# A four-layer kernel on one core: new order of the first and last steps, up product on 128 rows

### Which function is being tuned?

```python
# layer 0, expert e of 8: H = 256, I = 1024
h = gelu(x @ Wi[e] + bi[e]);  r = h @ Wo[e] + bo[e] + x;  x = layernorm(r) * gamma[e] + beta[e]
# layer 1: Af = A_grid * x (2 grids), Bf = B_grid * x (3 grids)
df = -(grad(Af0, rows) + grad(Af1, cols)) + 0.5 * (grad2(Bf0, rows) + grad2(Bf1, cols)
      + grad(grad(Bf2, cols), rows) + grad(grad(Bf2, rows), cols))
x = maximum(x + df * dt[b], 0)
# layer 2, one of three MLPs (c = 0, 1: two products; c = 2: three products)
x = layernorm(x + mlp_c(x)) * gamma + beta
# layer 3, adapter of width 64
h = gelu(x @ down_W.T + down_b);  h = h @ expert_W[i].T + expert_b[i] + domain_emb[i]
x = layernorm(h @ up_W.T + up_b + x) * gamma + beta
```

### Which lines change?

- Step 0 loads wi in four pieces, each with its own semaphore, and bi of batches 0 and 1 apart from wo; consts, rows and cols2 move from ScalarE's queue to later places in SyncE's.
- In steps 0 to 3 VectorE has an order of its own: the Euler step of batches 0 and 1 comes in the step of their stencil, and the bias of layer 0 for these two batches is added by VectorE, not by a DMA of GpSimd.
- All subtractions of the layer-2 weight split go to VectorE; their loads and ScalarE's part come a step earlier.
- Batches 0 and 1 no longer exchange edges.
- In step 4 `x3_transpose` of batch 0 comes behind `project`.
- `up_sb` gets a zero half for each s, so that the up product contracts over 128 rows.
- From batch 13 on (before: 14) layer 3's last normalisation is done by VectorE; GpSimd adds beta of batch 12 a step later; more warming products stand in the last three TensorE steps.

```diff
         def is_unexchanged(at):
-            return is_last(at)
+            return isinstance(at.n, int) and (at.n < EXCHANGED or at.n == B - 1)
...
# sync
                     if is_step(j, odd, 0):
-                        sp.dma_start(wo_sb[0][:, BI:], ...).then_inc(wi_ahead, 16)
-                        sp.dma_start(wi_sb[:, :, :I0 // 2], wi_e[:, :, :I0 // 2]).then_inc(wi_ahead, 16)
-                        sp.dma_start(wi_sb[:, :, I0 // 2:], wi_e[:, :, I0 // 2:]).then_inc(wi_loaded, 16)
+                        for c in range(CHUNKS):
+                            sp.dma_start(wi_sb[:, c], wi_e[:, c]).then_inc(first_wi[c], 16)
+                            if c == 0:
+                                sp.dma_start(wo_sb[0][:, BI:], ...).then_inc(first_bi, 16)
...
                     if is_step(j, odd, 1):
+                        sp.dma_start(wo_sb[1][:, BI:], ...).then_inc(first_bi, 16)
+                        load_x(At(0, 0, 0))
                         sp.dma_start(grid_sb[:], grids).then_inc(grids_loaded, 16)
+                    if is_step(j, odd, 2):
+                        layer2_raw_loads()
...
# gpsimd
-                for n, (buf, block, size) in enumerate(w2_raw[:W2_BY_POOL]):
-                    pool.wait_ge(w2_split_act, n + 1)
-                    nc.gpsimd.tensor_tensor(w2_lo[:, block:block + size, :], buf[:], ...)
...
                 if is_step(j, odd, B + 1):
...
                     inverse_deviation3(ln3)
-                    add_layer3_beta(ln3)
                     return
                 if is_step(j, odd, B + 2):
                     add_layer2_bias(l2)
                     inverse_deviation(2, l3)
+                    add_layer3_beta(At(j, odd, 6))
                     adapter_shift(l3)
                     add_layer2_beta(l3)
-                    mean3(ln3)
                     inverse_deviation3(ln3)
                     last_inverse_deviation2(l2)
...
# vector, step B + 2
                     layer3_residual(ln3)
                     hidden_low(l2)
+                    drained_centred(ln3)
                     layer2_statistics(l2)
+                    drained_scaled(ln3)
                     last_normalise2(l2)
-                    affine_beta3(ln3)
                     return
...
# vector, steps 0 to 3
+                    if ln0.on and not l2.on:
+                        scaled0(ln0)
+                        stencil_rows(ln0)
+                        stencil_rows_end(ln0)
+                        add_first_bias(l0)
+                        split(new, range(CHUNKS))
+                        column_factors()
+                        stencil_columns(ln0)
+                        euler_step(ln0)
+                        layer0_statistics(l0)
+                        centred0(l0)
+                        return
...
+                    split_layer2(0, W2_FIRST)
+                    x2_low(l2)
+                    scaled0(ln0)
+                    stencil_rows(ln0)
+                    stencil_rows_end(ln0)
+                    split_layer2(W2_FIRST, len(w2_raw))
+                    split(new, range(2))
+                    hidden_low(l2)
+                    split(new, range(2, CHUNKS))
+                    stencil_columns(ln0)
+                    euler_step(ln0)
+                    layer0_statistics(l0)
+                    centred0(l0)
+                    add_layer2_beta()
+                    return
...
# tensor
                 for s in range(ST):
-                    half = slice(s * A3, (s + 1) * A3)
-                    mm = nc.tensor.matmul(up_ps[:, s], hid2[half, :], up_sb[half, :], start=True, stop=True)
+                    mm = nc.tensor.matmul(up_ps[:, s], hid2[:], up_sb[:, s], start=True, stop=True)
...
                 if is_step(j, odd, B + 3):
-                    keep_warm(2)
+                    keep_warm(8)
                     x3_transpose(l3, norm2_last, ST)
-                    keep_warm(2)
+                    keep_warm(4)
                     down_product(l3)
+                    keep_warm(1)
                     expert_product(l3)
+                    keep_warm(1)
                     up_product(l3)
                     return
...
                 if is_step(j, odd, B + 1):
+                    keep_warm(5)
                     layer2_first(l2, c)
                     layer2_hidden(l2, c)
+                    keep_warm(5)
                     rows_of_stencil(ln0)
                     x3_transpose(l3, norm_act[2], ST * (l3.n + 1))
+                    keep_warm(4)
                     layer2_out(l2, c)
...
-                    keep_warm(4)
+                    keep_warm(8)
                     x3_transpose(l3, norm_act[2], ST * (l3.n + 1))
...
-                if l3.on:
+                if l3.on and not is_step(j, odd, 4):
                     x3_transpose(l3, norm_act[2], ST * (l3.n + 1))
+                if is_step(j, odd, 2):
+                    pe.wait_ge(consts_loaded, 16)
+                    rows_of_stencil(ln0)
...
+                if is_step(j, odd, 4):
+                    x3_transpose(l3, norm_act[2], ST * (l3.n + 1))
```

More of the change, by code:

```diff
@@ L94, in stencil_constants @@
     lo, hi = slice(0, P), slice(P, S)
+    assert not plus[P, hi].any() and not minus[P - 1, lo].any()
     own = [plus[hi, hi].copy(), minus[lo, lo].copy(), plus[hi, lo].copy(), minus[lo, hi].copy()]
-    assert not plus[P, hi].any() and not minus[P - 1, lo].any()
     plus[P, hi], minus[P - 1, lo] = minus[P - 1, hi], plus[P, lo]
@@ L149, in program @@
         x_sb = [sb(f"x_sb{i}", [P, ST, H]) for i in two]
-        rows0_sb = [sb(f"rows0_sb{i}", [P, 2, H]) for i in two]
+        rows0_sb = [sb(f"rows0_sb{i}", [P, 3, H]) for i in two]
         b2b_sb = [sb(f"b2b_sb{i}", [P, 2]) for i in two]
@@ L183, in program @@
         shift3 = sb("shift3", [P, 1])
[L186 to L191, removed]
+        w2_raw = [(hA, W1_NR, NA), (x3[0], W1_TSR, ST), (y[0], W1_SR, ST), (y[1], W1_SR + ST, ST),
+                  (x3[1], W2_TSR, ST), (r[3], W3_SR, ST)]
+        assert sum(size for _, _, size in w2_raw) == L2_BLOCKS
+        W2_FIRST = 4
         h_ps = ps("h_ps", [P, 4, S])
@@ L210, in program @@
         w2_raw_loaded, wi_loaded = sem("w2_raw_loaded"), sem("wi_loaded")
-        wi_ahead = sem("wi_ahead")
+        first_xT, first_bi, first_wi = sem("first_xT"), sem("first_bi"), [sem(f"first_wi{c}") for c in range(CHUNKS)]
+        small_loaded = sem("small_loaded")
         wo_loaded = [sem(f"wo_loaded{i}") for i in two]
@@ L281, in is_drained, with is_drained3 @@
             return isinstance(at.n, int) and at.n >= DRAIN
+        def is_drained3(at):
+            return isinstance(at.n, int) and at.n >= DRAIN3
         def pipeline(eng, step, last_lag, first_pair):
@@ L378, in step @@
                 if at.on and not is_unexchanged(at):
-                    wait(sp, edges_act, 2 * (at.n + 1))
+                    wait(sp, edges_act, 2 * (at.n + 1 - EXCHANGED))
                     passed()
@@ L443, in mean3 @@
             def mean3(at):
-                if not at.on or is_drained(at):
+                if not at.on or is_drained3(at):
                     return
@@ L472, in add_row @@
                                     accum_op=ALU.add).then_inc(signal, 16)
-            def split_layer2():
-                for n, (buf, block, size) in enumerate(w2_raw[:W2_BY_POOL]):
-                    pool.wait_ge(w2_split_act, n + 1)
-                    nc.gpsimd.tensor_tensor(w2_lo[:, block:block + size, :], buf[:],
-                                            w2_hi[:, block:block + size, :].bitcast(F32), ALU.subtract
-                                            ).then_inc(w2_split_step, 1)
             def add_layer0_bias(at):
-                if not at.on:
+                if not at.on or isinstance(at.n, int) and at.n < 2:
                     return
@@ L498, in add_layer2_beta @@
             def add_layer2_beta(at):
-                if not at.on or is_last(at) or is_before_drained(at):
+                if not at.on or is_beta_by_dve(at):
                     return
@@ L509, in add_layer3_beta @@
             def add_layer3_beta(at):
-                if not at.on or is_drained(at) or is_before_drained(at):
+                if not at.on or is_drained3(at):
                     return
@@ L562, in _, with split_layer2 @@
             nc.scalar.activation(gelu_ready[:], zero_sb[0:1, 0:1], ACT.Gelu)
[L563 to L569, removed]
+            act.dma_start(dt_sb[:], dt.partition_broadcast(P)).then_inc(small_loaded, 16)
+            act.dma_start(ends_sb[:], ends).then_inc(small_loaded, 16)
+            def split_layer2():
                 act.wait_ge(w2_raw_loaded, 16 * len(w2_raw))
-                for buf, block, size in w2_raw[parts]:
+                for buf, block, size in w2_raw:
                     nc.scalar.activation(w2_hi[:, block:block + size, :], buf[:], ACT.Copy).then_inc(w2_split_act, 1)
@@ L586, in split @@
                 for c in chunks:
[L587 to L590, removed]
```

(124 more changed lines are left out.)

169 lines of the change are left out of this document (85 added, 84 removed).

### Where does the old version spend its time?

How to read it: one execution, slowest core, us unless ns; L and a number is a source line. 1 busy time by engine, 2 the same in 40 slices (tenths; PEclk the granted TensorE clock), 3 DMA queues, 4 the chain that set the end, 5 groups by cost and what they waited for, 6 DMA issues and landing times.

```text
span 398.1 us, 8922 instructions
## 1 busy us (share of the span) xinstructions
PE 364.5 (92%) x2300; PEld 320.3 (80%) x2301; DVE 328.0 (82%) x746; ACT 243.8 (61%) x593; POOL 139.4 (35%) x230
## 2 busy tenths in 40 slices
PE   7898886999999899999999999999999999967581
PEld 6887776989898798989898989898988989846550
DVE  1379999999769998999994999999976958899283
ACT  1545291747649494949495585858582955646520
POOL 0100161323326262635261444444441614532420
PEclk9899996999999999999999999999999999999866
DMA  6896890939239594959593696969690943440501
GB/s 245 342 358 240 279 328 7 323 64 325 46 117 264 175 257 116 292 129 291 128 299 88 206 223 204 225 191 238 188 241 15 300 113 61 81 85 9 108 26 54
DMA packets 33502, 72.48 MB, mean 182 GB/s; under 512 B 9410, under 2 KB 12226, under 8 KB 29378
## 3 DMA queue, kind: packets, MB, share of 16 engines
q1 hardware_dynamic: 24258, 55.39, 39.8%
q0 software_dynamic: 8496, 15.47, 23.2%
q10 hardware_dynamic: 720, 1.26, 0.9%
HBM read 64.21 MB, written 4.19 MB: 172 GB/s over the span
## 4 chain that ended last, share of the span: by engine, by line
PE 71%; DVE 9%; ACT 3%; issue 2%; DMA 1%; POOL 1%; DVEq 0%; SPq 0%; ACTq 0%; POOLq 0%
PE o_ps L1192 21%; PE h_ps L1164 18%; PE l2o_ps L1164 8%; PE l2h_ps L1164 5%; PE l2h_ps L1242 4%; PE l_ps L1312 3%; PE l_ps L1313 3%; PE pair_ps L1206 3%; PE pair_ps L1279 2%; PE pair_ps L1294 2%; DMA p_plus<-edges 1%; DVE r L852 1%; PE pair_ps L1286 1%; ACT r L597 1%; DVE p_minus L1036 1%
## 5 line engine op out<-in xcount | busy, mean ns | idle before, releaser
L1192 PE MATMUL o_ps<-wo_sb,hT 128*128 128x256 f32 x512 | 116.6, 382 | 1.9 <-ACT hT L628 1.9
L1192 PEld LDWEIGHTS o_ps<-wo_sb,hT 128*128 128x128 f32 x512 | 95.0, 190 | 15.2 <-issue 2.3
L628 ACT ACTIVATE hT<-h_ps,wo_sb 128x256 f32<-128x256 f32 x128 | 52.0, 474 | 69.1 <-PE h_ps L1164 63.1
L1164 PE MATMUL h_ps<-xT_hi,wi_lo 128*128 128x256 f32 x256 | 73.8, 288 | 4.1 <-DVE wi_lo L968 2.8
L1164 PE MATMUL h_ps<-xT_hi,wi_hi 128*128 128x256 f32 x256 | 73.1, 285 | 0.0
L1164 PE MATMUL h_ps<-xT_lo,wi_hi 128*128 128x256 f32 x256 | 73.0, 285 | 0.0
L1164 PEld LDWEIGHTS h_ps<-xT_hi,wi_lo 128*128 128x128 f32 x256 | 49.7, 194 | 5.0 <-issue 4.4
L1164 PEld LDWEIGHTS h_ps<-xT_lo,wi_hi 128*128 128x128 f32 x256 | 49.8, 195 | 0.1
L1164 PEld LDWEIGHTS h_ps<-xT_hi,wi_hi 128*128 128x128 f32 x256 | 49.7, 194 | 0.0
L968 DVE TENSOR_TENSOR wi_lo<-wi_sb,wi_hi 128x512 fp32r<-128x512 f32 x64 | 41.1, 685 | 0.2 <-ACT wi_hi L590 0.2
L441 POOL TENSOR_TENSOR rstd<-mv,minus_half 128x2 f32<-128x2 f32 x16 | 11.4, 715 | 73.2 <-DVE mv L865 73.2
(11 more groups left out here) (151 smaller groups left out, 884.4 us busy)
## 6 DMA issues: line engine op xcount, KB each, us to landing
wo_sb<-in_wo SPq DMA_DIRECT2D x15, 1028.0 KB, 9.2
wi_sb<-in_wi SPq DMA_DIRECT2D x15, 1024.0 KB, 5.8
xT_sb<-in_xT SPq DMA_DIRECT2D x16, 256.0 KB, 2.8
x_sb<-in_x SPq DMA_DIRECT2D x16, 256.0 KB, 9.8
rows_sb<-in_rows SPq DMA_DIRECT2D x16, 256.0 KB, 11.2
x_sb<-in_bias POOLq DMA_DIRECT2D x16, 256.0 KB, 9.9
x<-in_bias POOLq DMA_DIRECT2D x16, 256.0 KB, 6.9
x<-beta_sb POOLq DMA_DIRECT2D x14, 256.0 KB, 3.3
```

The costliest lines, as they stand in the source:

```text
L628: nc.scalar.activation(hT[at.buf][:, it, :], h_ps[:, it % 4, :], ACT.Gelu, bias=wo_sb[at.buf][:, BI + it:BI + it + 1]).then_inc(h_act, 1)
L1164: mm = nc.tensor.matmul(target, lhs, rhs, start=(n == 0), stop=(n == len(passes) - 1))
L1192: mm = nc.tensor.matmul(o_ps[:, s, :], hT[at.buf][:, it, s * P:(s + 1) * P], wo_sb[at.buf][:, it * H:(it + 1) * H], start=(it == 0), stop= ...
```

### What were the times without the change?

| what | value |
|---|---|
| median of 3 runs | 399.18 us (397.8 to 400.12) |
| profiled execution | 399.79 us, span 398.1 us |
| busy PE / DVE / ACT / POOL | 364.5 / 328.0 / 243.8 / 139.4 us |
| mean granted TensorE clock | 0.967 |
| DVE busy in 30:40, 40:50, 50:60, 60:70 | 9.73, 9.69, 9.96, 9.47 us |
| PE busy in the same windows | 8.34, 8.52, 8.38, 7.01 us |
| PE busy in 80:90, 90:100, 100:110 | 10.00 us each |
| PE busy in 350:360, 360:370, 370:380, 380:390 | 6.25, 7.69, 5.52, 7.65 us |
| granted clock in 370:380, 380:390 | 0.83, 0.66 |
| first warming products | 1.67 to 9.49 us |
| first `hidden` product | 11.85 us |
| last layer-3 transposes start | 384.41 us |
| last VectorE operation starts | 393.08 us |

### Faster or slower?

Faster: a run takes 1.2% less time than it did.

The changed kernel took 394.28 us (median of 4 runs, 393.72 to 395.63) against 399.65 us (median of 4) for the kernel before: ratio 0.9881, 95% interval 0.9846 to 0.9916. It is faster by about 5.4 us; 9.7 us were forecast. The profiled execution took 394.52 us.

A forecast was written before the change was run, and what follows sets the result against it. The prediction took VectorE to set the pace up to step 4, full TensorE in the middle (about 20 us a step), an engine relay at the end. 399.2 - 5 (start) - 4.7 (end) = 389.5 us, range 385 to 394.

The forecast's parts named there:

- this cause: Last steps: GpSimd's reciprocal for batch 14 starts at 371.42, behind batch 12's beta row, though its statistics were ready about 366.7.
- the move of the next layer-2 output: Last steps: without the beta row ahead, this output ends near 374.6 instead of 378.9 us, partly by full clock.
- the start: Up to step 4: VectorE's seam into step 4 comes some 4 us sooner; with TensorE's savings, 5 us taken.
- Its terms for VectorE: Up to step 4: about 4.3 us back, 2.4 and 1.2 us added, unbroken run beginning about 2.3 us sooner.
- VectorE's slow stretch: Before step 4: VectorE operations slow while GpSimd ran layer-2 subtractions; dropping this gives about 4.3 us back.
- The end: Last steps, a relay of engines: earlier reciprocal and layer-2 output, warming products and full clock sum to 4.7 us saved.
- full clock behind the eight warming products: Last steps: eight warming products (3.4 us) hold the last transposes until about 380.8; full clock saves 1.1 us behind them.
- The up product: Up product on 128 rows: should cost 0.85 us instead of 0.63, given back by the product behind it; net nothing.
- The strongest counter-case: Early layer-2 loads delay batches 2 and 3, TensorE idles, low-clock warming blocks last products: 401 us; slower by over 0.5%: 0.04.

### Why was the prediction wrong?

The forecast was 389.5 us, with 385 to 394; the kernel took 394.28 us, faster as forecast but by 5.4 us instead of 9.7.

**The main cause of the measured gain** is one line of order on GpSimd. Before, the DMA that adds the beta row of batch 12 stood ahead of the bias and the reciprocal of batch 14 and made GpSimd wait for VectorE; the last relay of engines stood still behind it. With this line alone put back, the changed kernel took 399.41 us, ratio 1.0000 to the kernel before (0.9967 to 1.0033), and the reciprocal began at 369.67 instead of 365.74 us. That is 5.1 us for one line. It is about the whole gain only because the other parts nearly cancel: the new start is worth 2.6 us (396.28 us with all last steps as before, against 398.83 for the kernel before on that chip), and the added warming products cost 3.3 us (390.97 us with the old counts). The prediction named this cause and sized the move of the next layer-2 output at 4.3 us (378.9 to 374.6). Counted from the last `hidden` product it came out at 4.1 us: 46.72 us before, 42.66 us after (373.03 less 330.37). That part was right.

**The step that failed is the start: "as TensorE also gets two edge exchanges less and the Euler step earlier, I take 5 us".** In the traces it was 1.8 us (the last `hidden` product at 330.37 instead of 332.17 us; 1.6 to 3.1 over five kernels with this start), and 2.6 us by the medians just named. The sum itself was loose. Its terms for VectorE, 4.3 us back, 2.4 and 1.2 added, 2.3 from the earlier begin, give 3.0 us and not "some 4", and the last 1 us was put on two changes without a price for either. What came before that step held all the same: VectorE's slow stretch beside GpSimd's subtractions went (its 2.23 us were one operation on two columns, not two), and VectorE was at its first operation of step 4 (the scaling of layer 0, batch 2) at 67.54 us, where before it came at 71.02: 3.5 us sooner, forecast some 4.

The gain was lost on TensorE afterwards. Its order in step 4 puts the down product of batch 0 ahead of the layer-2 product of batch 1, and ScalarE made the operand of that down product only behind the split of batch 4. So TensorE waited 3.82 us. The down product still began 4.45 us sooner than before (79.22 for 83.67). But from 80 to 85 us the granted clock was 0.54: the first layer-2 product took 2.86 us where other steps show 1.43 to 1.63, and from the down product to the next `hidden` product it took 8.97 us without a wait (79.22 to 88.19), before 6.40 (83.67 to 90.07). These 2.6 us are most of what was missing, and the prediction had no term for them. A kernel with the same start and the same wait, whose clock came back sooner (0.79), took 7.81 us for that piece.

With ScalarE's two copies moved ahead of that split, and nothing else, the wait was 1.26 us, and that `hidden` product began at 85.77 us, 4.3 us ahead of before and 1.2 to 3.0 us ahead of the five kernels without the move. The kernel took 392.97 us, 1.3 us less, with intervals that overlap; so the place of the loss is shown by the traces, and its size at the end is not sharp. The prediction read VectorE's pace and took for granted that TensorE could follow it; it did not walk through the new order of ScalarE and TensorE in step 4.

The Trainium skill, page "TensorE: Matmul & The Clock Gate", section "What's actually happening", says that an idle TensorE falls back to 1.2 GHz and that activity releases it. These traces agree: both stretches at low clock told here (0.54 at 80 us, 0.66 at 375 us with the beta row put back) stand behind a TensorE wait (3.82 us; 2.15 and 0.71 us).

**The end was 3.8 us instead of 4.7** in the two traces. The last transposes began 3.0 us sooner, counted from the last `hidden` product, where 3.6 were forecast, and behind them 0.8 us were saved instead of 1.1. Two larger errors hide in these small ones. The order was worth more than forecast: with all warming products back at their old counts the stretch from the last `hidden` product to the end fell from 65.9 us to 59.4 us, 6.5 us; by the medians of two kernels that have the new start and the old counts and differ in the new order of the last steps alone it is 5.3 us (396.28 and 390.97). The added warming took back 2.7 us, and gave nothing: with the old counts and the new order the granted clock stayed at 1.00 through the last product, and that kernel took 390.97 us. The prediction counted full clock behind the eight warming products (1.1 us behind the last transposes); it was there without the added ones, by the shorter waits. Its statement that eight warming products hold the last transposes was right: they began 2.4 us behind the operation that frees them, and with two in place of eight the stretch was 2.0 us shorter (60.1 us, kernel 391.44 us).

**The up product** on 128 rows was forecast to change nothing, and it changed nothing: 0.86 + 1.42 us for it and the next product, before 0.63 + 1.60, and a loop step of 20.09 us for 20.12. It was not run by itself.

**The strongest counter-case**, early layer-2 loads that delay wi and wo, was seen in a small form. The load of wi of batch 2 took 11.26 us from issue to landing, where before no load of wi took over 8.0 us in the first 60 us, and VectorE stood idle 1.33 us at 33 us behind it. It did not turn the result.

### What carries over to other kernels?

Where an engine with a fixed order serves several batches, look in the drain for the instruction that waits for a late producer ahead of one whose input is long ready: moving one such line was worth 5.1 us here. When the engine that sets the pace is sped up, follow the next engine through the same step in its new order before the gain is booked; an operand made late on a third engine can eat it, and the slow clock behind the wait adds to the price (2.6 us here). Remove the wait first, and add warming products only where a low granted clock is left; on the last path they are work like any other.

### What did the runs show of the hardware?

- The low clock's price came on top of the wait's: with the beta row put back the reciprocal started 3.9 us later, but the stretch to the end was 4.9 us longer, and the layer-2 output after the wait ran in a stretch with a granted clock of 0.66 and took 2.92 us instead of 1.41.
- The same wait did not cost the same each time: behind 3.82 us of waiting the granted clock from 80 to 85 us was 0.54 in the changed kernel and 0.79 in one with the same code up to there, and the next `hidden` product came 1.2 us sooner (86.95 for 88.19).
- In the kernel with the new order and the old, smaller warming counts, TensorE from 370 to 380 us was busy 3.69 and 3.87 us of 5, with waits of at most 0.5 us between its pieces, and kept a granted clock of 1.00. In the kernel with all last steps as before, a wait of 3.85 us at 368 to 372 us was followed by 0.64 and 0.50.
- Two 64-row products on the two halves of the array showed 0.63 us together, but the next product took 0.18 us longer than behind 128-row products (1.60 for 1.42 us): a short row can hide its cost in the row behind it.
- A VectorE operation on two columns took 2.32 us instead of 0.16 while one GpSimd subtraction of 128x1024 elements ran, and ended with it (53.30 and 53.28 us).
